# Edge rows of 256 and step work by pairs and fours in a graph-attention layer

## The diff under test

Rows of edges have 256 entries. Each row against a window is a pair of steps that share the window, so there are 220 pairs, 440 steps and 28 chunks, the last of them half full. The two steps of a pair are accumulated in one PSUM bank and added to `agg` once. Products, reductions and weightings on VectorE cover four steps each; the pieces of the chain move to the slots between them. The indices of a chunk are copied at once and earlier, where before they were copied by fours after the weighting. One border tile (129 entries a step) serves both scan directions. The last gather of `combine` has 8 in flight where it had 16.

```diff
-EROWS = -(-(E // 128 + 1) // 8) * 8
-STEPS = 416
-CH = STEPS // U
+W2 = 256
+EROWS = E // W2 + 1
+PAIRS = EROWS - 1 + NT
+STEPS = 2 * PAIRS
+CH = -(-STEPS // U)
+PC = U // 2
+QUADS = U // 4
...
-        prod = sb("prod", [128, 2, 2, D])
+        prod = sb("prod", [128, 2, 4, D])
-        pv = sb("pv", [128, 4, H, VW])
-        pq = [ps(f"pq{i}", [128, 512]) for i in range(2)]
+        pv = sb("pv", [128, 8, H, VW])
+        pq = [ps(f"pq{i}", [128, 1024]) for i in range(2)]
-        pa = [ps(f"pa{i}", [TT, 512]) for i in range(4)]
+        pa = [ps(f"pa{i}", [TT, 512]) for i in range(2)]
...
# GpSimd: the gathers
-                                pool.wait_ge(S.idx_ready, 8 * k + 4 * par + u // 4 - 7)
-                                pool.wait_ge(S.pv_made, U * k + U // 2 * par + u // 2 + 2 - U)
+                        if u == 0:
+                            pool.wait_ge(S.idx_ready, 2 * k + par - 1)
+                        if u % 4 == 0:
+                            pool.wait_ge(S.pv_made, 2 * QUADS * k + QUADS * par + u // 4 + 1 - 2 * QUADS)
...
# ScalarE: the indices
-                def stage(c, par, q):
-                    r = slice(4 * q, 4 * q + 4)
-                    act.wait_ge(S.pv_made, U // 2 * c + 2 * q + 2)
-                    act.activation(m.idx[:, par, r], at(m.src_e, c + 2)[:, r], ACT.Copy).then_inc(S.idx_ready, 1)
+                def stage(n, par):
+                    act.wait_ge(S.prod_made, QUADS * n)
+                    act.activation(m.idx[:, 1 - par, :], at(m.src_e, n + 1), ACT.Copy).then_inc(S.idx_ready, 1)
...
# VectorE: weighting and adding
-                    for g in range(U // 2):
-                        two = slice(2 * g, 2 * g + 2)
-                        wait(dve, S.summed, U // 2 * c + g - 1)
-                        dve.tensor_tensor(pv[:, 2 * (g % 2):2 * (g % 2) + 2, :, :],
-                                          slot[1 - par][:, two, D:KV].rearrange("p i (h c) -> p i h c", h=H),
-                                          spread(ph[:, :, two].rearrange("p h i -> p i h"), 3, VW), ALU.mult).then_inc(S.pv_made, 1)
...
-                            for u in range(2 * (g - LATE), 2 * (g - LATE) + 2):
-                                add(c, u, wins[u])
+                    for q in range(quads(c)):
+                        four = slice(4 * q, 4 * q + 4)
+                        wait(dve, S.summed, PC * c + 2 * q - 2)
+                        dve.tensor_tensor(pv[:, 4 * (q % 2):4 * (q % 2) + 4, :, :],
+                                          slot[1 - par][:, four, D:KV].rearrange("p i (h c) -> p i h c", h=H),
+                                          spread(ph[:, :, four].rearrange("p h i -> p i h"), 3, VW), ALU.mult).then_inc(S.pv_made, 1)
...
+                            for p in range(2 * q - 2, 2 * q):
+                                add(c, p, wins[p])
...
# TensorE: the sums
-                            wait(pe, S.added, U * c + u - 2)
...
-                        mm = pe.matmul(pa[u % 4][:, 0:H * VW], hot[:, u % 8, :], pv[:, u % 4, :, :].rearrange("p h c -> p (h c)"),
-                                       start=True, stop=True)
+                        wait(pe, S.added, PC * c + p - 1)
+                        wait(pe, S.hot_made, QUADS * c + p // 2 + 1)
+                        pe.wait_ge(S.pv_made, QUADS * c + p // 2 + 1)
+                        for u in range(2 * p, 2 * p + 2):
+                            mm = pe.matmul(pa[p % 2][:, 0:H * VW], hot[:, u % 8, :], pv[:, u % 8, :, :].rearrange("p h c -> p (h c)"),
+                                           start=(u % 2 == 0), stop=(u % 2 == 1))
+                        mm.then_inc(S.summed, 1)
```

More of the change, by code:

```diff
@@ L33 @@
 AHEAD = 4
-EROWS = -(-(E // 128 + 1) // 8) * 8
-STEPS = 416
-CH = STEPS // U
-TG, TP = 4, STEPS // 4
-LATE = 2
+W2 = 256
[5 more added lines that the diff above has]
+QUADS = U // 4
+REST = CH * U - STEPS
+TG, TP = 2, PAIRS // 2
 LG = 5
-RG, RP = 4, EROWS // 4
+RG, RP = 2, EROWS // 2
 VW = HD + 1
+FETCH = 8
 KV = D + H * VW
@@ L46 @@
 EPS = 1e-5
-assert CH == NT + 1 and EROWS * 128 >= E and EROWS - 1 + NT <= STEPS and CAP == 489
+assert EROWS * W2 >= E and EROWS % 2 == 0 and PAIRS % 2 == 0 and REST == U // 2 and CH % 2 == 0 and CAP == 489
 def spread(ap, axis, n):
@@ L128, in edge_tables @@
         wfound = sb("wfound", [RP, RG])
[L129 to L133, removed]
+        pen2 = sb("pen2", [128, CH * U])
+        loc_e = sb("loc_e", [128, CH * U])
+        iota_i = sb("iota_i", [RP, PAIRS])
+        before = m.q3.rearrange("p t a d -> p (t a d)")[0:RP, 0:RG * PAIRS].rearrange("p (g i) -> p g i", g=RG)
         ones = sb("ones_t", [RP, 2], BF16)
@@ L279, in _ @@
                     dve.wait_ge(S.rows_in[g], 16)
-                    st.then(dve.tensor_copy(src_f[:, g, :], got[:, g, 128:256]))
-                    st.link(dve.tensor_copy(dst_f[:, g, :], got[:, g, 0:128]))
+                    st.then(dve.tensor_copy(src_f[:, g, :], got[:, g, W2:2 * W2]))
+                    st.link(dve.tensor_copy(dst_f[:, g, :], got[:, g, 0:W2]))
                     st.link(dve.tensor_scalar(dst_f[:, g, :], dst_f[:, g, :], win0[:, g:g + 1], None, ALU.subtract))
@@ L291, in _ @@
                 dve.wait_ge(S.tbl_turned, 1)
-                dve.wait_ge(S.tbl_const, 5)
+                dve.wait_ge(S.tbl_const, 7)
                 le = loc_e[:, :]
@@ L295, in _ @@
                 for g in range(TG):
-                    st.then(dve.tensor_copy(le[:, g * TP:(g + 1) * TP], psl[:, g, 0:TP]))
-                    st.then(dve.tensor_copy(m.src_e.rearrange("p a b -> p (a b)")[:, g * TP:(g + 1) * TP], pss[:, g, 0:TP]))
+                    r = slice(2 * g * TP, 2 * (g + 1) * TP)
+                    for to, ps in ((le, psl), (m.src_e.rearrange("p a b -> p (a b)"), pss)):
+                        st.then(dve.tensor_copy(to[:, r].rearrange("p (a s) -> p a s", s=2),
+                                                ps[:, 2 * g:2 * g + 2, 0:TP].rearrange("p s a -> p a s")))
                 st.settle()
@@ L338, in _ @@
                 for g in range(RG):
-                    last = pe.matmul(pst[0:2, 0:STEPS], ones[:, :], before[:, g, :], start=(g == 0), stop=(g == RG - 1))
+                    last = pe.matmul(pst[0:2, 0:PAIRS], ones[:, :], before[:, g, :], start=(g == 0), stop=(g == RG - 1))
                 last.then_inc(S.rows_counted, 1)
@@ L354, in _ @@
                 for g in range(TG):
-                    pe.transpose(psl[:, g, 0:TP], dst_f[:, g, :], m.ident[0:TP, 0:TP])
-                    last = pe.transpose(pss[:, g, 0:TP], src_f[:, g, :], m.ident[0:TP, 0:TP])
+                    for s in range(2):
+                        half = slice(s * 128, (s + 1) * 128)
+                        pe.transpose(psl[:, 2 * g + s, 0:TP], dst_f[:, g, half], m.ident[0:TP, 0:TP])
+                        last = pe.transpose(pss[:, 2 * g + s, 0:TP], src_f[:, g, half], m.ident[0:TP, 0:TP])
                 last.then_inc(S.tbl_turned, 1)
@@ L482, in _ @@
                 tiles(dve, body)
-                penalties(NT)
-                any_border(NT)
+                for c in range(NT + 1, CH):
+                    borders(c)
+                for c in range(NT, CH):
+                    penalties(c)
+                for c in range(NT, CH):
+                    any_border(c)
             @block.scalar
@@ L809, in rounds, with windows_of, quads @@
             body(None, CH - 1, None, 0, CH // 2)
-        def windows_of(chunk, steps, engines):
+        def windows_of(chunk, pairs, engines):
             return nc.values_load_multi_w_load_instructions(
-                flat(m.win_of[0:1, bass.ds(chunk, 1), steps]), engines=engines, min_val=0, max_val=NT - 1,
+                flat(m.win_of[0:1, bass.ds(chunk, 1), pairs]), engines=engines, min_val=0, max_val=NT - 1,
                 skip_runtime_bounds_check_because="edge_tables clamps the windows to 0 .. NT - 1")[1]
+        def quads(chunk):
+            return QUADS // 2 if isinstance(chunk, int) and chunk == CH - 1 else QUADS
         with nc.Block() as block:
@@ L835, in _, with gather @@
                 gather_chunk(pool, m, 1, slot[1])
[L836 to L839, removed]
-                                pool.wait_ge(S.idx_ready, 8 * k + 4 * par + u // 4 - 7)
-                                pool.nop(nofuse=True)
-                                pool.wait_ge(S.pv_made, U * k + U // 2 * par + u // 2 + 2 - U)
-                                pool.nop(nofuse=True)
-                            pool.indirect_dma_start(slot[par][:, u, :], None, m.kv_d,
-                                                    bass.IndirectOffsetOnAxis(ap=m.idx[:, par, u:u + 1].bitcast(U32), axis=0)).then_inc(S.arrived[par * 8 + u // 2], 16)
+                def gather(k, par, steps):
+                    for u in range(steps):
+                        if u == 0:
+                            pool.wait_ge(S.idx_ready, 2 * k + par - 1)
+                            pool.nop(nofuse=True)
+                        if u % 4 == 0:
```

(131 more changed lines are left out.)

151 lines of the change are left out of this document (76 added, 75 removed).

## What the kernel has to compute

```python
xn = layernorm(x)
q, k, v = xn @ Wq.T + bq, xn @ Wk.T + bk, xn @ Wv.T + bv     # 8 heads of 32
sim  = (q[dst] * k[src]).sum(per head) * scale               # one row per edge
p    = exp(sim - segment_max(sim, dst)[dst])
attn = p / segment_sum(p, dst)[dst]
agg  = segment_sum(attn * v[src], dst)                       # 3125 x 256
x1   = x + agg @ Wo.T + bo + linear_attention(xn)
out  = x1 + experts(layernorm(x1))                           # top 1 of 8, capacity 489
```

## The kernel as it stood

| | before |
|---|---|
| median of 3 runs | 1730.21 us |
| the profiled execution, its own time | 1727.26 us |
| its span in the profile | 1725.5 us |
| PE / PEld busy | 1053.7 / 684.7 us |
| DVE busy | 971.8 us |
| ACT / POOL busy | 431.8 / 537.2 us |
| granted TensorE clock, mean | 0.762 |

### Its profile

How to read it: one execution, slowest core, us unless ns; L and a number is a source line. 1 busy time by engine, 2 the same in 40 slices (tenths; PEclk the granted TensorE clock), 3 DMA queues, 4 the chain that set the end, 5 groups by cost and what they waited for, 6 DMA issues and landing times. The chain is left out here.

```text
span 1725.5 us, 20777 instructions
## 1 busy us (share of the span) xinstructions
PE 1053.7 (61%) x4059; PEld 684.7 (40%) x4060; DVE 971.8 (56%) x2394; ACT 431.8 (25%) x1253; POOL 537.2 (31%) x608
## 2 busy tenths in 40 slices
PE   0489483656566555566566655566558707999950
PEld 0255251433343333343333433343335605676630
DVE  5479865767666666667666766666777400000026
ACT  1222251322222222222222322222232401212111
POOL 1234425333334344343333444343300060000034
PEclk9699765787768687667766787667879558999975
DMA  4622404443344444444334444444300023423214
GB/s 140 117 88 65 124 15 123 117 118 111 113 123 124 118 131 133 118 125 121 111 111 122 130 133 131 122 117 129 99 1 0 0 77 135 141 87 138 87 41 120
DMA packets 86446, 179.36 MB, mean 104 GB/s; under 512 B 14979, under 2 KB 51909, under 8 KB 86413
## 3 DMA queue, kind: packets, MB, share of 16 engines
q0 software_dynamic: 39872, 117.67, 24.9%
q1 hardware_dynamic: 42125, 57.30, 10.4%
q10 hardware_dynamic: 4416, 4.01, 0.7%
HBM read 157.65 MB, written 21.63 MB: 104 GB/s over the span
## 5 line engine op out<-in xcount | busy, mean ns | idle before, releaser
L1099 PE MATMUL at_pa<-at_pv,at_hot 128*125 128x264 f32 x832 | 321.0, 531 | 225.3 <-DVE agg L973 130.8
L1099 PEld LDWEIGHTS at_pa<-at_pv,at_hot 128*125 128x125 f32 x832 | 192.7, 252 | 325.4 <-issue 251.0
L1042 PE MATMUL at_pq<-q,at_hotT 125*128 x1248 | 230.5, 327 | 82.5 <-DVE at_prod L981 58.0
L845 POOL DMA_INDIRECT slot<-kv_d,idx x192 | 182.8, 952 | 295.2 <-ACT idx L854 240.1
L845 POOL DMA_INDIRECT at_slot<-kv_d,idx x192 | 182.9, 952 | 289.5 <-ACT idx L854 236.7
L1042 PEld LDWEIGHTS at_pq<-q,at_hotT 125*128 125x128 bf16 x1248 | 141.6, 113 | 167.7 <-issue 114.9
L973 DVE TENSOR_TENSOR agg<-agg,at_pa 125x264 f32 x416 | 176.7, 425 | 35.6 <-remote 8.9
L1426 DVE TENSOR_TENSOR yb<-xp,b 128x256 f32<-128x256 f32 (+1 forms) x32 | 13.6, 425 | 270.0 <-PE xp L1457 270.0
L1016 DVE TENSOR_TENSOR at_pv<-at_slot,at_pp 128x528 f32<-128x528 f32 x104 | 71.8, 701 | 124.3 <-remote 78.2
L902 DVE TENSOR_REDUCE at_sc<-at_prod 128x16 f32<-128x512 f32 x208 | 139.4, 670 | 0.0
L1016 DVE TENSOR_TENSOR at_pv<-slot,at_pp 128x528 f32<-128x528 f32 x104 | 71.8, 701 | 119.1 <-remote 69.3
(11 more groups left out here) (295 smaller groups left out, 1405.0 us busy)
## 6 DMA issues: line engine op xcount, KB each, us to landing
w<-in_w SPq DMA_DIRECT2D x16, 1024.0 KB, 7.3
at_locrow<-loc_d SPq DMA_DIRECT2D x26, 500.0 KB
slots_d<-slot SPq DMA_DIRECT2D x7, 512.0 KB
kv_d<-vst SPq DMA_DIRECT2D x25, 128.9 KB
base<-in_x SPq DMA_DIRECT2D x5, 625.0 KB
kv_d<-kst SPq DMA_DIRECT2D x25, 125.0 KB
slot<-kv_d,idx POOLq DMA_INDIRECT x192
at_slot<-kv_d,idx POOLq DMA_INDIRECT x192
```

The source lines that it names most:

```text
L845: pool.indirect_dma_start(slot[par][:, u, :], None, m.kv_d, bass.IndirectOffsetOnAxis(ap=m.idx[:, par, u:u + 1].bitcast(U32), axis=0)).the ...
L1042: mm = pe.matmul(pq[j % 2][:, (u % 2) * D:(u % 2 + 1) * D], hotT[:, u, :], at(m.q3, window)[:, part, :], start=(part == 0), stop=(part == 2))
L1099: mm = pe.matmul(pa[u % 4][:, 0:H * VW], hot[:, u % 8, :], pv[:, u % 4, :, :].rearrange("p h c -> p (h c)"), start=True, stop=True)
```

## Forecast, written ahead of the run

Edge stage: 26 chunks of 38.3 us, each a gapless VectorE stretch (16.9 us), then weighting and adding with idle time (21.4 us). Work terms about minus 58 us, idle minus 35: 1730 - 93, about 1637; predicted 1640, range 1570 to 1735 us.

## Timing with the edit

New time over old: 1.1006, so slower.

The changed kernel takes 1905.74 us (median of 8 runs, 1901.14 to 1909.43) against 1730.46 us before: a ratio of 1.1006, 95% interval 1.0989 to 1.1023 (ratios here come from the means of the runs, so they differ a little from those of the medians). The profiled execution took 1910.74 us, its span 1909.0 us.

A forecast was written before the change was run, and what follows sets the result against it.

The forecast's parts named there:

- The additions: Edge stage, VectorE: 416 additions become 220, so 83 us leave, half from the busy stretch, half from the weighting stretch.
- products, reductions and weightings by fours: VectorE, edge stage: half as many instructions of twice the length, a tenth of 0.68 us fixed; zero net with 6% more steps.
- the idle time should shrink too: Before the weightings: half the instructions and no gather waiting for a ScalarE copy per quad; a seventh of 243 us, minus 35.
- The rival that I named: Weighting stretch set by gathers, not VectorE: keeps 21.4 us, chunks of 37.3 us, kernel 1750 us; slower was given 0.16.
- the chunks: Edge stage: one and a half more chunks with their scans and round trips add about 15 us of work.
- The tables and the stages up to the first scan: Table stage: half as many instructions and one border tile, minus 10 us.
- Scans stacked in fewer slots: Edge-stage scans: with fewer slots a round trip to TensorE may show, adding 20 us.

## Afterwards

### Why the prediction failed

I forecast 1640 us, 5% faster, with a range to 1735; the kernel takes 1905.74 us, 10% slower than 1730.46.

**The main cause of the outcome.** For each chunk of 16 steps GpSimd issues 16 gathers (indirect DMAs that fetch keys and values), one every 1.26 us. While such a train runs without a pause, TensorE's signals that a pair of sums is done, from some 6 us on, reach VectorE and ScalarE late, the last of them when the train is over: 11.6 us after its start with 8 gathers, 17.0 with 12, mostly 21 to 23 with 16 (22.6 in the chunk read closest). Before the change the last four gathers waited for a weighting that itself stood behind such a signal, so that a train had 12. The change weights by fours: its last weighting needs only the fourth pair of sums and comes early, the indices are copied in one go ahead of time, and nothing breaks the train any more. The stretch of weightings and additions grew from 21.4 to 25.3 us a chunk while its own work shrank. With nothing but the last four gathers held back, the changed kernel took 1787.79 us: 118 of the 175 us are gone. Moving TensorE's other work out of the way (1918.22 us) or cutting the gathered bytes to a quarter (1914.57 us) did not help.

**What was right.** The additions: 83 us of VectorE were to leave, and 83.0 did (176.7 to 93.7). That products, reductions and weightings by fours would cost nothing net was close: together they fell by 24 us. I had taken a tenth of their 0.68 us as fixed; a product went from 0.683 us for two steps to 1.220 for four, so the fixed part is 0.15 us, about a fifth.

**The step that failed: "the idle time should shrink too", by a seventh of 243 us.** These 243 us are what VectorE idled before its weightings in the kernel before. I took two readings of that idle time, gathers or many small instructions, and added a gain that only the second gives. The gathers do it: in the kernel before, the signal that ends the wait comes 17.0 us after a train's start in chunk after chunk, and with its first train held to 8 gathers it came at 11.6 (that kernel still took 1761.29 us against 1739.82 unchanged, since the other eight then held up the products). I even counted it as a gain that the gathers no longer wait for ScalarE; it is what lengthened the train. The idle time before additions and weightings went from 279 to 441 us.

**The rival that I named** was the right one, that the gathers set the stretch of weightings and additions, at 1750 us. It kept the stretch at its 21.4 us, and did not ask how the change alters the train. Its 1750 us lies near the 1787.79 us of the changed kernel with the pause put back, but far from the 1905.74 us without it.

**A term that was mis-sized: the chunks.** I priced one and a half more chunks at 15 us of work. A chunk costs its whole length, waits included: one and a half chunks of 38.3 us are 57 us. A term of about this size is most of what stays when the last four gathers are held back: the chunks then lie 37.7 us apart, but there are 28 of them, the last half full, and from the first chunk's scan to the last one's they take 1017.7 us where the old kernel takes 958.5. No run isolates this count; it is worked out from the starts of the scans.

**Small terms.** The tables and the stages up to the first scan were to save 10 us and lost 10 (325.5 against 315.5 us); why was not tried. Scans stacked in fewer slots were to cost 20 us. VectorE's waiting before the products did rise, from 29 to 111 us, most of it for TensorE, but the stretch from the first product to the rescaling grew by only half a microsecond a chunk, by my estimate some 15 us over all chunks.

**What stays open.** Which part of GpSimd's work on a gather holds TensorE's signals, and by what way, no run shows. The trace's record of semaphores has the count by which TensorE reports its finished pairs change at 735.22 and at 744.37 us, just before those who wait for it go on, which puts the delay before the count and not with them. Whether TensorE's late sums really ran when their rows say, or later, is open. Fetching of instructions is not it as far as the trace shows: between 500 and 1200 us no packet of an instruction queue stands in either kernel. The mean granted clock of TensorE from the first scan to the last was 0.73 before, 0.66 after and 0.69 with the last four gathers held; what of the rest goes to it no run isolates.

### What to carry to other kernels

An idle time put down to "remote" is to be priced only after asking what runs beside it: line up the moment it ends with the start of the DMA train on another engine, over several chunks, and see whether the offset is constant. A change that makes a consumer free its buffers earlier, or drops a wait, also changes how long the producer runs without a pause; here a lost pause cost more than 83 us of saved work gave. And where the passes of a loop follow one another, one more pass is to be priced at the whole length of a pass, waits included, and not at its busy time.

### What the runs showed of the hardware

- A train of indirect gathers on GpSimd delayed what TensorE signalled, with a quarter of the bytes as with all: in a chunk of each run 22.63 us from the first of 16 gathers to the sixth addition, at 199 GB/s and at 64 GB/s (medians over the chunks 22.5 and 21.2 us).
- The delay followed the number of gathers: 11.6, 17.0 and 22.6 us for 8, 12 and 16 in one chunk each, that is 1.8 to 2.8 us after the last gather's row ended. Some held signals passed earlier: with 16 gathers the fifth addition went on 13.5 us into the train. VectorE's own signal to TensorE passed in the middle of a train: an addition at 735.36 of 0.43 us was followed by TensorE's next pair at 736.02.
- Beside weightings and additions, sums whose rows ended in the first 6 us of a train were seen within 0.6 us by an engine that waited for them. Beside the products, with a second train of 8, spread queries whose rows ended at most 4.4 us into it were seen only at 10.9 us, in one chunk.
- With no gather beside it the work from the rescaling to the sixth addition took 11.4 us, less than half of the 25.4 us beside a train of 16.
